# Low-rank factors of the first feed-forward part in two pieces on three engines, with dummy products during the first loads

**Profile.** How to read it: one execution, slowest core, us unless ns; L and a number is a source line. 1 busy time by engine, 2 the same in 40 slices (tenths; PEclk the granted TensorE clock), 3 DMA queues, 4 the chain that set the end, 5 groups by cost and what they waited for, 6 DMA issues and landing times.

```text
span 2399.1 us, 49525 instructions
## 1 busy us (share of the span) xinstructions
PE 2333.5 (97%) x15144; PEld 1246.0 (52%) x15440; DVE 1805.4 (75%) x3025; ACT 1450.5 (60%) x2487; POOL 1520.0 (63%) x1306
## 2 busy tenths in 40 slices
PE   6999999999999999999999999999999999999996
PEld 3444444444555555555555555555555555555553
DVE  7778864656777777777777777777777777777777
ACT  5355532226666666666666666666666666666663
POOL 3445435676767666667666677777666666676663
PEclk9999999999999999999999999999999999999998
DMA  8022220002322222222222222222222222222234
GB/s 250 27 49 48 48 36 5 27 18 81 70 65 65 68 61 60 60 65 65 63 65 62 60 60 64 66 66 68 64 65 66 63 60 60 65 63 62 67 89 123
DMA packets 361141, 155.31 MB, mean 65 GB/s; under 512 B 309648, under 2 KB 331152, under 8 KB 360592
## 3 DMA queue, kind: packets, MB, share of 16 engines
q1 hardware_dynamic: 358992, 150.66, 26.0%
q10 hardware_dynamic: 2112, 4.19, 0.5%
HBM read 75.07 MB, written 8.40 MB: 35 GB/s over the span
## 4 chain that ended last, share of the span: by engine, by line
PE 87%; DVE 7%; issue 3%; ACT 1%; DMA 1%; SPq 0%; DVEq 0%; POOL 0%; POOLq 0%; ACTq 0%
PE bank L2151 47%; PE bank L2143 27%; PE bank L1323 6%; PE bank L1374 3%; PE bank L914 2%; PE bank L812 1%; DVE s L763 1%; DVE h_lo L757 1%; DMA h_hi<-up_B_dram 0%; DVE xn_lo L321 0%; DVE u L753 0%; DVE g L749 0%; DVE stats L246 0%; PE bank L900 0%; DMA xnT_lo<-y_sum 0%
## 5 line engine op out<-in xcount | busy, mean ns | idle before, releaser
L1637 POOL TENSOR_TENSOR region<-region 128x512 bf16<-128x512 f32 x128 | 162.2, 1267 | 367.9 <-ACT region L1760 367.9
L2005 DVE TENSOR_TENSOR y_sum<-bank,y_sum 128x512 f32<-128x512 f32 x488 | 327.7, 682 | 89.5 <-PE bank L2143 89.5
L2151 PE MATMUL bank<-xnT_hi,w_lo 128*128 128x512 f16 x1024 | 388.1, 379 | 6.6
L2143 PE MATMUL bank<-ow_hi,x_sb 128*128 128x512 f16 x1024 | 387.7, 380 | 6.1 <-DVE x_sb L1996 2.4
L2151 PE MATMUL bank<-xnT_hi,w_hi 128*128 128x512 f16 x1024 | 388.1, 379 | 2.4 <-DVE region L1935 2.1
L2151 PE MATMUL bank<-xnT_lo,w_hi 128*128 128x512 bf16 x898 | 340.3, 379 | 0.0
L2151 PE MATMUL bank<-xsum_hi,w_lo 128*128 128x512 f16 x768 | 291.1, 379 | 5.0
L2151 PE MATMUL bank<-xsum_hi,w_hi 128*128 128x512 f16 x768 | 291.1, 379 | 0.5 <-ACT gate L1731 0.3
L989 POOL TENSOR_TENSOR w_lo<-w_stage,w_hi 128x1792 bf16<-128x1792 f32 x64 | 230.0, 3594 | 75.9 <-ACT w_hi L985 75.7
L2151 PE MATMUL bank<-xsum_lo,w_hi 128*128 128x512 bf16 x673 | 255.1, 379 | 0.0
L1731 ACT ACTIVATE region<-bank 128x512 f32<-128x512 f32 x256 | 152.7, 597 | 157.9 <-PE bank L2151 157.9
(11 more groups left out here) (255 smaller groups left out, 5834.7 us busy)
## 6 DMA issues: line engine op xcount, KB each, us to landing
w_stage<-proj_w_dram SPq DMA_DIRECT2D x128, 256.0 KB, 2.8
ow_stage<-out_w_dram SPq DMA_DIRECT2D x32, 256.5 KB, 2.7
w_stage<-w_dram SPq DMA_DIRECT2D x24, 224.0 KB, 2.6
x_spill<-x_sb SPq DMA_DIRECT2D x4, 1024.0 KB, 4.0
x_sb<-x_dram SPq DMA_DIRECT2D x3, 1024.0 KB, 11.5
region<-gate_q_dram SPq DMA_DIRECT2D x5, 512.0 KB, 10.2
region<-up_q_dram SPq DMA_DIRECT2D x5, 512.0 KB, 10.0
region<-down_q_dram SPq DMA_DIRECT2D x5, 512.0 KB, 4.2
```

Of the source, the lines that this page charges most:

```text
L1637: nc.gpsimd.tensor_tensor(k_lo[:, b, half(n)], k_f[:, half(n)], k_hi[:, b, half(n)], ALU.subtract).then_inc(k_lo_done, 1)
L2005: nc.vector.tensor_tensor(yt, bank[C_BANK[n % 2]][:], yt, ALU.add).then_inc(y_done, 1)
L2143: mm = nc.tensor.matmul(out, w, a, start=start and n == 0, stop=stop and n == len(pairs) - 1)
L2151: mm = nc.tensor.matmul(out[:], w, a, start=n == 0 and not onto, stop=n == len(pairs) - 1, skip_group_check=onto)
```

**Old kernel.**

| what | value |
|---|---|
| time, median of 3 runs | 2404.84 us (2400.02 to 2407.19) |
| the profiled execution's own time | 2400.93 us |
| span of its profile | 2399.1 us |
| PE busy | 2333.5 us (97%) |
| DVE busy | 1805.4 us (75%) |
| POOL busy | 1520.0 us (63%) |
| ACT busy | 1450.5 us (60%) |
| PE busy from 0 to 10 us | 0.00 us |
| PE busy from 10 to 20 us | 7.35 us |
| DVE busy from 40 to 50 us | 9.79 us |

**Task.**

```python
def _qlinear(x, q, scale, A, Bm):                 # H = 512, I = 1376, rank R = 32
    w = (q.astype(jnp.float32) - Q_ZERO) * (scale * Q_STEP)[:, None]
    y = jnp.einsum('bsh,oh->bso', x, w)
    return y + LR_SCALE * (x @ A @ Bm)
...
xn = _layernorm(x, axis=-1)                       # x: 2 x 1024 tokens, 512 wide
g = _qlinear(xn, gate_q, gate_scale, gate_A, gate_B)
u = _qlinear(xn, up_q, up_scale, up_A, up_B)
h = _silu(g) * u
x = x + _L0_attn_ref(xn, ...) + _qlinear(h, down_q, down_scale, down_A, down_B)
xn = _layernorm(x, axis=-1)
x = x + _L1_attn_ref(xn, ...) + _L1_ffn_ref(xn, ...)   # most of the kernel's time
```

**Patch.** The B loads are cut by columns: columns 0 to 255 of both factors (tiles 0 and 1) are loaded where all of B was, the other 1152 columns after x of the second block. VectorE prepares the first piece. Of the second, ScalarE does the scaled copy, within tile 0 of the first block, and GpSimd scales and subtracts after its first seven chunks. TensorE waits for the first piece before the low-rank products of tile 0 and for the second before those of tile 2. TensorE also gets 40 products of the identity ahead of the first norm's transposes, two after each, and four after the last; their results are not used.

```diff
+    B_LOADS = 2 * (P // RANK)
+    B_stage = h_hi[:].rearrange("p o t -> p (o t)").bitcast(F32).rearrange("p (m c) -> p m c", m=2)
+    B_FIRST, B_REST = slice(0, 2 * P), slice(2 * P, INT0P)
+    B_split = w0["B"][:, 0:2 * INT0P].rearrange("p (m c) -> p m c", m=2)
+    W_IN = 16 * (7 + B_LOADS)
...
     def sync(sp):
+        def load_B(cols, done):
+            for m, name in enumerate(("gate_B", "up_B")):
+                for c in range(P // RANK):
+                    sp.dma_start(B_stage[c * RANK:(c + 1) * RANK, m, cols], t[name][:, cols]).then_inc(done, 16)
...
             if i + 1 == UP_READY[0]:
-                for m, name in enumerate(("gate_B", "up_B")):
-                    for c in range(P // RANK):
-                        sp.dma_start(B_stage[c * RANK:(c + 1) * RANK, m * INT0P:(m + 1) * INT0P], t[name]).then_inc(B_in, 16)
+                load_B(B_FIRST, B_in)
             if i + 1 in UP_READY[1:NBLK]:
                 load_x(UP_READY.index(i + 1))
+            if i + 1 == UP_READY[1]:
+                load_B(B_REST, w_in)
...
         for i in range(SPLIT_FIRST):            # GpSimd
             split_chunk(i)
+        pool.wait_ge(w_in, 16 * B_LOADS)
+        pool.wait_ge(B_step, 3)
+        pool.wait_ge(chunk_done, SPLIT_FIRST)
+        for m in range(2):
+            rest = B_stage[stack_rows[m]["again"], m, B_REST]
+            if m == 0:
+                pool.wait_ge(scale_done, 3)
+            nc.gpsimd.tensor_scalar(rest, rest, LRB, 1.0, ALU.mult, ALU.mult).then_inc(split_step, 1)
+            steps[0] += 1
+            pool.wait_ge(split_step, steps[0])
+        for m in range(2):
+            rows = stack_rows[m]["again"]
+            nc.gpsimd.tensor_tensor(B_split[rows, m, B_REST], B_stage[rows, m, B_REST], B_split[rows, m, B_REST],
+                                    ALU.subtract).then_inc(B_step, 1)
+            pool.wait_ge(B_step, 4 + m)
         block_of_tokens(0)
...
+                if isinstance(j, int) and o == 0:            # ScalarE, behind the activations of tile 0
+                    act.wait_ge(w_in, 16 * B_LOADS)
+                    nc.scalar.activation(B_split[:, :, B_REST], B_stage[:, :, B_REST], ACT.Copy, scale=LRB).then_inc(scale_done, 1)
...
-        dve.wait_ge(B_in, 16 * 8)
-        B = w0["B"]
-        nc.vector.tensor_scalar(B[:, 0:2 * INT0P], B_stage, LRB, None, ALU.mult).then_inc(B_step, 1)
+        dve.wait_ge(B_in, 16 * B_LOADS)
+        nc.vector.tensor_scalar(B_split[:, :, B_FIRST], B_stage[:, :, B_FIRST], LRB, None, ALU.mult).then_inc(B_step, 1)
         dve.wait_ge(B_step, 1)
-        for i, cols in enumerate((slice(0, INT0P), slice(INT0P, 2 * INT0P))):
-            rows = stack_rows[i]["again"]
-            nc.vector.scalar_tensor_tensor(B[rows, cols], B_stage[rows, cols], LRB, B[rows, cols], ALU.mult,
-                                           ALU.subtract).then_inc(B_step, 1)
+        for m in range(2):
+            rows = stack_rows[m]["again"]
+            nc.vector.scalar_tensor_tensor(B_split[rows, m, B_FIRST], B_stage[rows, m, B_FIRST], LRB,
+                                           B_split[rows, m, B_FIRST], ALU.mult, ALU.subtract).then_inc(B_step, 1)
...
+        def keep_busy(count):                        # TensorE
+            pattern = ident[:].bitcast(F16)
+            for _ in range(count):
+                nc.tensor.matmul(bank[UL][:, 0:2 * P], pattern[:, 0:P], pattern, start=True, stop=True)
...
         pe.wait_ge(id_done, 2)
+        keep_busy(40)
         for i in range(TPB):
             norm.pe_turn(pe, 0, i)
+            keep_busy(2)
+        keep_busy(4)
         pe.wait_ge(norm.lo_done, TPB)
...
-                if first and o == 0:
-                    pe.wait_ge(B_step, 3)
+                if first and o in (0, 2):
+                    pe.wait_ge(B_step, 5 if o else 3)
```

More of the change, by code:

```diff
@@ L423, in phase_layer0 @@
     assert SPLIT_AT[-1].stop == DOWN_READY
+    B_LOADS = 2 * (P // RANK)
     h_hi, h_lo = sb("h0_hi", [P, OT0, BLK], F16), sb("h0_lo", [P, OT0, BLK], BF16)
-    B_stage = h_hi[:].rearrange("p o t -> p (o t)").bitcast(F32)
+    B_stage = h_hi[:].rearrange("p o t -> p (o t)").bitcast(F32).rearrange("p (m c) -> p m c", m=2)
+    B_FIRST, B_REST = slice(0, 2 * P), slice(2 * P, INT0P)
+    B_split = w0["B"][:, 0:2 * INT0P].rearrange("p (m c) -> p m c", m=2)
+    W_IN = 16 * (7 + B_LOADS)
     assert OT0 * BLK // 2 == 2 * INT0P
@@ L608, in gpsimd @@
             split_chunk(i)
+        pool.wait_ge(w_in, 16 * B_LOADS)
[13 more added lines that the diff above has]
+            pool.wait_ge(B_step, 4 + m)
         block_of_tokens(0)
-        pool.wait_ge(w_in, 112)
+        pool.wait_ge(w_in, W_IN)
         nc.gpsimd.tensor_copy(route_hi[:], route_f[:]).then_inc(route_split, 1)
@@ L678, in project_qkv_weights @@
         def project_qkv_weights():
-            dve.wait_ge(w_in, 112)
+            dve.wait_ge(w_in, W_IN)
             nc.vector.tensor_reduce(w48[:, :, 0:QD], wq.rearrange("p k (d h) -> p k d h", h=NH0), AX_X,
```

**Predicted.** The first 72 us were taken as bound by arrival and preparation of B, then by VectorE. Of a 6 us ceiling, 2 us were to survive: 2404.8 - 2 = 2402.8; predicted 2402.5 us, between 2397.5 and 2406.5.

**Effect.** The edit hardly moved the run time (-0.13%).

The changed kernel takes 2399.76 us, median of 20 runs (2398.27 to 2401.53), against 2402.28 us of the kernel before (20 runs, 2398.99 to 2407.51) in the same comparison: a ratio of 0.9987, 95% interval 0.9981 to 0.9993. That is 2.5 us by the medians (the 2404.84 us of the table before were the median of three runs). The range is as telling as the median: before, single runs reached 2407.5 us; after, none passed 2401.6 us. The profiled execution of after took 2401.5 us, that of before 2400.93 us, so the two traces are one of the longest runs of the quicker kernel and a short run of the slower one. Their difference is not the result.

The account below looks back on a forecast made before the run.

Parts of the forecast that it names:

- the 2 us that were counted, in the first 72 us: Front of the kernel: VectorE takes up tile 2 earlier and, without idle time until 72 us, hands 2 us to TensorE.
- TensorE's first low-rank product moves from 28.1 to about 22 us: Start of the front: first product paced by TensorE's main products, about 22 us, else 24.6; ceiling of the gain 6 us.
- The rest of B then holds the product of tile 2, because GpSimd has it behind its seventh chunk: Tile 2's product: GpSimd starts B's rest at 29.7 us, takes 7.0 us, with waits 37 us; before, 38.00 us.
- VectorE takes tile 2 up at 39 to 40 us, 2 us earlier, and hands that on: Tile 2 on VectorE: taken up at about 39 to 40 us instead of 41.35; 2 us gained, handed on to TensorE.
- Nothing else moves: Rest of the kernel: no time changes beyond the 2 us gained in the front.
- The loss that was feared if GpSimd's work beside VectorE doubled in length (2409 us): GpSimd's 7 us stretch as 1.04 to 2.12: B's rest ready at 44 us, about 2409 us; slower by over 0.3%: 0.06.

**Why the number was right and the reason for it was not.**

The forecast was 2402.5 us from 2404.8, a gain of about 2 us, within 0.3%. The kernel gained 2.5 us (2399.76 against 2402.28 us, ratio 0.9987, 0.9981 to 0.9993). The size is right, but the 2 us that were counted, in the first 72 us, are for the most part not the ones that came: that the size fits is luck.

**Main cause of the measured outcome.** The dummy products lengthen TensorE's program ahead of everything else by 52 products and their weight loads, and so move the moment at which a packet of that program is fetched, from about 350 us to about 339 us. At 350 us it lay on a transposing transfer that TensorE's next stage waits for. Moving it back and forth moves the gain (ratios to the kernel before):

- With 52 products of one column, which shift the program and warm nothing, the kernel before took 2398.76 us, a ratio of 0.9985 (0.9976 to 0.9994).
- With 128 products, 40 of them full, which warm TensorE and bring the packet back onto the transfer, it took 2404.24 us, 1.0008 (0.9999 to 1.0017).
- With the whole change and 128 products the ratio was 0.9999 (0.9990 to 1.0008): no gain is left that can be told from noise.

Ten traces agree on the place. In the six with the packet on the transfer, it took 3.4 to 4.0 us; in the four with the packet elsewhere, the transfers that the chain shows there took 2.5 us. From the start of the tail stage of the first block, the first that TensorE bounds (71 to 74 us, 66.5 in the run without GpSimd's correction), to the end of the span the six needed 2326.8, 2330.7, 2331.1, 2327.3, 2329.1 and 2329.5 us, mean 2329.1, and the four 2326.4, 2327.3, 2325.9 and 2326.5 us, mean 2326.5. The difference, 2.6 us, is close to the measured gain of 2.5.

ScalarE's instructions, compared one by one between the traces from the tail stage on, show where it arises. At the wait for the long transfer the six fall 0.9 to 1.5 us behind the four (mean 1.2); with the change itself TensorE was busy for 9.02 us from 352 to 362 us, against 8.07 before. The rest goes with stretches of granted clock at half level between 72 and 600 us, each of which sets a trace back by 1.6 to 1.8 us: 1, 3, 3, 1, 2 and 3 of them in the six traces, 1, 2, 1 and 1 in the four. Apart from these two the traces run alike behind the front: they keep their distance within 0.4 us up to the wait, and from 600 to 2350 us within 0.1 us, with a few single starts off by up to 0.3. So the other packets of program, which moved as well, cost next to nothing by themselves.

That the length of TensorE's program ahead takes and gives the time is shown by the runs, and that 1.2 us of it are the wait for the long transfer by the traces. That the wait also brings more stretches of low clock is only argued: the first of them stands right behind it, at 361 to 364 us, in three of the six traces, but two of the six have no more stretches than the four, and no run took that wait alone and watched the clock.

**Point by point.**

- "TensorE's first low-rank product moves from 28.1 to about 22 us": right, it came at 20.82 us. The dummies did lift the early products from 0.61 to 0.38 us; with the pieces and no dummies it came at 23.84 us, where 24.6 was forecast.
- "The rest of B then holds the product of tile 2, because GpSimd has it behind its seventh chunk": right. GpSimd took 7.7 us instead of the 7.0 counted, and began at 30.45 us instead of 29.7; TensorE idled 6.46 us. With that correction left out the tail stage began at 66.47 instead of 72.40 us and the kernel took 2394.8 us.
- "VectorE takes tile 2 up at 39 to 40 us, 2 us earlier, and hands that on": mis-sized. In the trace of the change VectorE took it up at 41.46 us, against 41.35 before; the product came at 38.30 us, not 37, because the chunk ahead of GpSimd's part landed at 29.1 us. In the two other traces with the pieces and GpSimd's correction that chunk landed at 27.6 us, the product came at 36.63 and 36.71 us, and VectorE took tile 2 up at 39.80 and 39.87 us, as forecast. But with B whole it did so at 40.0 to 42.7 us (six traces, mean 41.1), so the step is worth 0.7 us on average, not 2. The tail stage tells the same: it began at 70.74, 70.80 and 72.40 us with the pieces, and at 70.96 to 73.64 us (six traces, mean 72.0) with B whole. This is inside the scatter that the landing of single transfers makes (with B whole, its last transfer landed between 18.9 and 21.4 us).
- "Nothing else moves": this failed, and it hid the real gain. Products added at the start moved a fetch of program that comes some 340 us later, and a wait with it.
- The loss that was feared if GpSimd's work beside VectorE doubled in length (2409 us) did not come: the work took 10% more than counted.

What stays open is a share of the pieces of their own. With the packet on the transfer, the pieces without dummies were 0.12% ahead (0.9979 to 0.9997), with a single stretch of low clock in their one trace; the pieces with 128 products had 0.9999, against 1.0008 with 128 products and B whole. With the packet elsewhere, the pieces added nothing: 0.9987 with them, 0.9988 and 0.9985 without. So up to some 2 us (0.1%) may be theirs while the packet lies on the transfer, and no run shows why that should vanish when it doesn't. The gain of the change doesn't need them: the longer program alone gives as much.

**What to carry to other kernels.**

When work is split so that a first piece unblocks an engine, price the second piece on the engine that now prepares it and on the first product that needs it: here TensorE's lead of 7.3 us at the first low-rank product lasted for two tiles. When a change adds instructions, compare the places of the instruction fetches in both traces before crediting the change, and test it with the same number of instructions that do almost nothing. And take several traces of the kernel before when its runs spread by 0.3%: the first one here lay 1.4 us under the median, with one stretch of low clock where two others had three, and showed only part of what makes the others longer.

**What the runs showed of the hardware that was not expected.**

- A single packet of program code (0.02 MB) beside a transposing transfer made it last 3.4 to 4.0 us instead of 2.5. The Trainium skill, "Runtime: NRT & Kernel Launch", section "Instruction fetch mechanics", says that programs are fetched in blocks of 16 KiB, 256 instructions, by a DMA queue of the engine's own, and that crossing a block is mostly hidden. The traces agree with the block: 128 products with their 128 weight loads brought the packet back to where it had been, and the queue moved 20 packets of 16 KiB instead of 19. It was not hidden where the packet fell on a transfer that the next stage waits for: the step behind that transfer came 0.9 to 1.5 us later, and 52 products of one column, which move the packet away, were worth 0.15% (0.06 to 0.24).
- The same kernel on the same inputs had TensorE's clock at half level once between 72 and 600 us in one trace and three times in two others; each stretch cost about 1.7 us, in spans of 2399.1, 2401.9 and 2404.1 us.
- Dummies that kept TensorE warm through the first 10 us nearly halved the time of the early products (0.38 instead of 0.61 us) and bought nothing by it: with B whole the first low-rank product started at 26.90 us with them and at 26.89 us with dummies of one column, because it waited for VectorE's preparation of B; with the pieces the product of tile 2 waited for GpSimd.
